# Windowed attention in a decoder layer: 64-query blocks for the second half of a batch, residual sums folded into weights

### What is the reference?

```python
# attention: 16 heads of 128, rotary embedding, causal window of 64
valid = (j > i - WINDOW) & (j <= i)                       # WINDOW = 64
scores = jnp.einsum('bhnd,bhkd->bhnk', q, k) * scale
scores = jnp.where(valid[None, None], scores, -jnp.inf)
att = jax.nn.softmax(scores, axis=-1)
out = jnp.einsum('bhnk,bhkd->bhnd', att, v)
...
# cross attention: mixes the 256 channels of x by a softmax made from ctx (4, 256, 128)
attention = jax.nn.softmax(energy, axis=-1)
x_m = jnp.einsum('bln,bmn->blm', teacher_logits, attention)
...
# feed-forward: dense 256x256 plus a gated low-rank part (8 experts, rank 16, top 2)
return out + LORA_ALPHA * lora
...
x = _layernorm(x + _L0_attn_ref(x, L0_attn_w_qkv, L0_attn_w_o), axis=-1)
x = _layernorm(x + _L0_xattn_ref(x, ctx_1024, ...), axis=-1)
x = _layernorm(x + _L0_ffn_ref(x, L0_ffn_weight, ...), axis=-1)
```

### Which lines change?

Scores: the 128 last queries of a batch are taken as two blocks of 64, each with the 128 keys that its window can reach; the first block's results go to partitions 0 to 63 of the bank, the second's to 64 to 127, and the first block's keys are laid in swapped order. Two transposes instead of three then bring the probabilities round, and the attention product is three matmuls of 128, 64 and 64 columns; a third arrangement of the values, made by two more ScalarE copies of 64 partitions, serves the middle block. Masks, exponentials and scalings handle 128 columns where they handled 192. Residuals: the identity is added to the cross attention's mixing matrix when it is normalised, and to the dense part of the feed-forward's weights once (`add_own`, GpSimd, in the first steps); `add_residual` and `add_dense` are gone, and the identity is loaded with 128 zero columns on each side.

```diff
 S0 = SEQ // 2
-S1 = SEQ - WINDOW
-SW = S0 + S1
+SW = 2 * S0
 FW = DM + EXPERTS + EXPERTS * RANK
...
         masked = sb("masked", [P, 2, SW])
-        probs = sb("probs", [P, 2, S0 + SEQ])
+        probs = sb("probs", [P, 2, SW])
         probs_T = sb("probs_T", [P, 2, SW])
-        vals = sb("vals", [P, 2, 2, 2, 2 * HD])
+        vals = sb("vals", [P, 2, 2, 3, 2 * HD])
         head_hi = sb("head_hi", [P, SLOTS, PAIR], F32R)
...
         mask = sb("mask", [P, SW])
-        ident = sb("ident", [P, P])
+        ident_pad = sb("ident_pad", [P, 3 * P])
+        ident = ident_pad[:, P:2 * P]
         cross_w = sb("cross_w", [P, 2 * CTX + 2])
...
         shift_done, x3_done_act = sem("shift_done"), sem("x3_done_act")
-        ff_ready, ff_copied, base_done, lmax_done, lexp_done, gate_step, lora_done = (
-            sem(n) for n in ("ff_ready", "ff_copied", "base_done", "lmax_done", "lexp_done", "gate_step",
+        ff_ready, ff_copied, own_added, lmax_done, lexp_done, gate_step, lora_done = (
+            sem(n) for n in ("ff_ready", "ff_copied", "own_added", "lmax_done", "lexp_done", "gate_step",
                              "lora_done"))
...
             sp.dma_start(mask[:, :], score_mask).then_inc(tab_in, 16)
-            sp.dma_start(ident[:, :], identity).then_inc(tab_in, 16)
+            sp.dma_start(ident_pad[:, :], identity).then_inc(tab_in, 16)
             load(WO, 0, 0)
...
                     pe.matmul(bank_s[b][:, 0:S0], q[:, o:o + P], k[:, o:o + P], start=True, stop=True)
-                    pe.matmul(bank_s[b][:, S0:SW], q[:, o + P:o + SEQ], k[:, o + WINDOW:o + SEQ],
-                              start=True, stop=True).then_inc(scores_ready, 1)
+                for b in range(2):
+                    o = b * SEQ
+                    third, fourth = o + P, o + P + WINDOW
+                    near = k[:, o + WINDOW:o + P + WINDOW].rearrange("p (a n) -> p a n", a=2)[:, ::-1, :]
+                    pe.matmul(bank_s[b][0:WINDOW, S0:SW], q[:, third:fourth], near,
+                              start=True, stop=True, skip_group_check=True)
+                    pe.matmul(bank_s[b][WINDOW:P, S0:SW], q[:, fourth:o + SEQ], k[:, third:o + SEQ],
+                              start=True, stop=True, skip_group_check=True).then_inc(scores_ready, 1)
             def transposes(it, slot):
...
                     pe.transpose(t[:, 0:P], p[:, 0:P], ident[:, :])
-                    pe.transpose(t[:, P:2 * P], p[:, P:2 * P], ident[:, :])
-                    pe.transpose(t[:, P + WINDOW:SW], p[:, 2 * P:3 * P], ident[:, :]).then_inc(t_ready, 1)
+                    pe.transpose(t[:, P:SW], p[:, P:SW], ident[:, :]).then_inc(t_ready, 1)
             def attend(it, slot):
...
                     v = vals[:, pair, b, :, j * HD:(j + 1) * HD]
-                    pe.matmul(bank_o[:, o:o + P + WINDOW], v[:, 0, :], probs_T[:, b, 0:P + WINDOW],
-                              start=True, stop=False, skip_group_check=True)
-                    pe.matmul(bank_o[:, o + P:o + SEQ], v[:, 1, :], probs_T[:, b, P + WINDOW:SW],
-                              start=False, stop=True, skip_group_check=True).then_inc(o_ready, 1)
-
-            def add_residual(part, bank, stop):
-                return pe.matmul(bank[:, 0:DM], ident[:, :], acc[:, part[0], :], start=False, stop=stop)
+                    third, fourth = P, P + WINDOW
+                    pe.matmul(bank_o[:, o:o + third], v[:, 0, :], probs_T[:, b, 0:third],
+                              start=True, stop=True, skip_group_check=True)
+                    pe.matmul(bank_o[:, o + third:o + fourth], v[:, 2, :], probs_T[:, b, third:fourth],
+                              start=True, stop=True, skip_group_check=True)
+                    pe.matmul(bank_o[:, o + fourth:o + SEQ], v[:, 1, :], probs_T[:, b, fourth:SW],
+                              start=True, stop=True, skip_group_check=True).then_inc(o_ready, 1)
             def last_out_project(part):
...
                         mm = pe.matmul(bank_xm[i][:, m * SEQ:(m + 1) * SEQ], x1_T(part)[:, k, m * P:(m + 1) * P],
-                                       mix_T[:, i // 2, k, :], start=(k == 0),
-                                       stop=(k == KT - 1 and not residual_in_bank(1, part)))
-                if residual_in_bank(1, part):
-                    mm = add_residual(part, bank_xm[i], True)
+                                       mix_T[:, i // 2, k, :], start=(k == 0), stop=(k == KT - 1))
                 mm.then_inc(xm_ready, n)
             def x2_transposes(part):
...
                 if part == B0:
-                    pe.wait_ge(ffn_in, 48)
+                    pe.wait_ge(own_added, 2)
                 for m in range(n):
...
                               start=(k == 0), stop=False)
-                add_residual(part, bank_f[part[0]], False)
             def lora_transposes(part):
...
                     dve.tensor_scalar(probs[:, b, 0:S0], probs[:, b, 0:S0], rinv[:, b, 0:1], None, ALU.mult)
-                    dve.tensor_scalar(probs[:, b, P + WINDOW:], probs[:, b, P + WINDOW:], rinv[:, b, 1:2],
+                    dve.tensor_scalar(probs[:, b, S0:SW], probs[:, b, S0:SW], rinv[:, b, 1:2],
                                       None, ALU.mult).then_inc(probs_done, 1)
             def head_low(it, slot):
...
                 for m in range(2):
-                    last = dve.tensor_scalar(energy[:, b, m, :], energy[:, b, m, :], xinv[:, b, m:m + 1],
-                                             None, ALU.mult)
+                    own = ident_pad[:, (1 - m) * P:(3 - m) * P]
+                    last = dve.scalar_tensor_tensor(energy[:, b, m, :], energy[:, b, m, :], xinv[:, b, m:m + 1],
+                                                    own, ALU.mult, ALU.add)
                 last.then_inc(energy_done, 1)
             def split_x_first():
...
                 dve.wait_ge(xm_ready, end(part))
-                dve.tensor_tensor(rows(part), bank_xm[i][:, 0:n * DM].rearrange("p (m n) -> p m n", m=n),
-                                  rows(part), ALU.add).then_inc(x2_summed, n)
+                dve.tensor_copy(rows(part), bank_xm[i][:, 0:n * DM].rearrange("p (m n) -> p m n", m=n)
+                                ).then_inc(x2_summed, n)
                 dve.wait_ge(x2_summed, end(part))
...
             def ln3_sums(part):
                 i, n = part
-                dve.wait_ge(base_done, end(part))
                 dve.wait_ge(f_ready, end(part))
                 dve.tensor_tensor(rows(part), bank_f[i][:, 0:n * DM].rearrange("p (m n) -> p m n", m=n),
-                                  rows(part), ALU.add).then_inc(x3_summed, n)
+                                  ff(part)[:, :, 0:DM], ALU.add).then_inc(x3_summed, n)
                 dve.wait_ge(x3_summed, end(part))
...
-            for b in range(2):
-                dve.memset(probs[:, b, P:P + WINDOW], 0.0).then_inc(zeroed, 1)
             dve.memset(power[:, :], -0.5).then_inc(zeroed, 1)
...
                                    scale=-1.0, accum_out=rsum[:, b, 0:1])
-                    act.activation(probs[:, b, P + WINDOW:], masked[:, b, S0:SW], ACT.Exp, bias=nmin[:, b, 1:2],
+                    act.activation(probs[:, b, S0:SW], masked[:, b, S0:SW], ACT.Exp, bias=nmin[:, b, 1:2],
                                    scale=-1.0, accum_out=rsum[:, b, 1:2]).then_inc(exp_done, 1)
             def copy_values(it, slot):
...
                 wait(act, o_ready, it, 2 * pair, 2, -4)
-                act.activation(vals[:, pair, b, :, :].rearrange("p m n -> p (m n)"), bank_vy[:, :],
-                               ACT.Copy).then_inc(v_copied, 1)
+                low, high = slice(0, WINDOW), slice(WINDOW, P)
+                act.activation(vals[:, pair, b, 0:2, :].rearrange("p m n -> p (m n)"), bank_vy[:, :], ACT.Copy)
+                act.activation(vals[low, pair, b, 2, :], bank_vy[low, 2 * HD:4 * HD], ACT.Copy)
+                act.activation(vals[high, pair, b, 2, :], bank_vy[high, 0:2 * HD], ACT.Copy).then_inc(v_copied, 1)
             def step(it, slot):
...
                 add_bias(n)
-            act.wait_ge(zeroed, 3)
+            act.wait_ge(zeroed, 1)
             all_steps(act, step)
...
                     inverse_std(1, B0)
-                if last(it, slot, 2):
-                    add_dense(B0)
+                if first(it) and slot == 3:
+                    add_own()
                 if last(it, slot, 3):
...
-            def add_dense(part):
-
-                pool.wait_ge(ff_copied, end(part))
-                pool.tensor_tensor(rows(part), rows(part), ff(part)[:, :, 0:DM],
-                                   ALU.add).then_inc(base_done, part[1])
-
-            pool.wait_ge(zeroed, 3)
+            def add_own():
+
+                pool.wait_ge(ffn_in, 48)
+                pool.wait_ge(tab_in, 64)
+                for k in range(KT):
+                    own = ffn_w[:, k, k * P:(k + 1) * P]
```

(15 more changed lines are left out.)

### Where does the old version spend its time?

One profiled execution on the slowest core, in us unless ns is written; L12 is line 12 of the kernel. 1 busy time (PEld: TensorE's weight loads), 2 busy tenths in 40 slices (PEclk: granted clock), 3 DMA queues, 4 the chain that ended last, 5 costly groups with the idle time before them and its releaser, 6 DMA issues.

```text
span 339.2 us, 7039 instructions
## 1 busy us (share of the span) xinstructions
PE 320.8 (95%) x2048; PEld 287.2 (85%) x2048; DVE 292.0 (86%) x923; ACT 161.1 (47%) x496; POOL 164.5 (49%) x157
## 2 busy tenths in 40 slices
PE   5799799999999999999999999999999999999894
PEld 2579698999999999999999999999998878987772
DVE  0699999899989998999999989998999999978784
ACT  2486554555555555544444444444444335442351
POOL 0647756566656665654444444444446333413433
PEclk9999989999999999999999999999999999999999
DMA  6905202122211121011010110001101000000002
GB/s 209 407 23 154 81 13 64 62 65 63 62 62 62 62 62 62 31 34 31 31 34 31 33 34 32 31 31 31 31 31 33 0 3 0 1 33 3 0 14 79
DMA packets 9926, 17.98 MB, mean 53 GB/s; under 512 B 1200, under 2 KB 2224, under 8 KB 9776
## 3 DMA queue, kind: packets, MB, share of 16 engines
q1 hardware_dynamic: 9904, 17.71, 15.9%
HBM read 16.66 MB, written 1.05 MB: 52 GB/s over the span
## 4 chain that ended last, share of the span: by engine, by line
DVE 57%; issue 20%; ACT 10%; PE 6%; POOL 2%; DMA 2%; DVEq 1%; ACTq 1%; SPq 1%; POOLq 0%
DVE rope L671 12%; DVE rope L669 11%; DVE rope L670 7%; DVE head_lo L694 6%; ACT probs L929 5%; ACT probs L931 5%; DVE masked L679 3%; DMA stage<-w_qk_dram 2%; DVE stats L769 2%; DVE probs L689 2%; DVE acc L701 2%; DVE rinv L686 2%; DVE acc L779 2%; POOL rstd L1127 1%; DVE probs L688 1%
## 5 line engine op out<-in xcount | busy, mean ns | idle before, releaser
L1085 POOL TENSOR_TENSOR qk_lo<-stage,qk_hi 128x512 fp32r<-128x512 f32 x32 | 41.9, 1311 | 68.5 <-ACT qk_hi L911 68.5
L1092 POOL TENSOR_TENSOR qr<-rope 128x512 f32<-128x512 f32 x32 | 40.7, 1272 | 46.1 <-DVE rope L671 46.1
L929 ACT ACTIVATE probs<-masked,nmin 128x128 f32<-128x128 f32 x64 | 25.3, 395 | 69.2 <-DVE nmin L679 69.2
L1092 POOL TENSOR_TENSOR kr<-rope 128x512 f32<-128x512 f32 x32 | 41.3, 1292 | 25.5 <-DVE rope L671 25.5
L938 ACT ACTIVATE vals<-bank_vy 128x512 f32<-128x512 f32 x32 | 19.1, 596 | 55.0 <-PE bank_vy L344 54.7
L344 PE MATMUL bank_vy<-v_hi,x_hi 128*128 (+1 forms) x128 | 36.8, 288 | 0.8 <-DVE acc L701 0.7
L344 PE MATMUL bank_vy<-o_hi,head_hi 128*128 (+1 forms) x122 | 36.9, 302 | 0.0
L344 PE MATMUL bank_vy<-v_hi,x_lo 128*128 (+1 forms) x128 | 36.2, 282 | 0.0
L344 PE MATMUL bank_vy<-v_lo,x_hi 128*128 (+1 forms) x128 | 36.1, 282 | 0.0
L679 DVE CUSTOM_DVE_ANT_0 masked<-bank_s,mask 128x128 f32<-128x128 f32 (+1 forms) x128 | 34.1, 319 | 2.2 <-issue 1.0
L344 PE MATMUL bank_vy<-o_hi,head_lo 128*128 (+1 forms) x122 | 34.4, 282 | 0.0
(11 more groups left out here) (175 smaller groups left out, 967.2 us busy)
## 6 DMA issues: line engine op xcount, KB each, us to landing
stage<-w_qk_dram SPq DMA_DIRECT2D x32, 256.0 KB, 2.7
stage<-w_v_dram SPq DMA_DIRECT2D x8, 256.0 KB, 3.0
stage<-w_o_dram SPq DMA_DIRECT2D x8, 256.0 KB, 2.8
acc<-x_nat_dram SPq DMA_DIRECT2D x1, 1024.0 KB, 7.7
kr<-ctx_T_dram SPq DMA_DIRECT2D x2, 256.0 KB, 3.3
rope<-x_T_dram SPq DMA_DIRECT2D x1, 512.0 KB, 6.3
energy<-x_T_dram SPq DMA_DIRECT2D x1, 512.0 KB, 5.0
out_dram<-acc SPq DMA_DIRECT2D x2, 256.0 KB, 2.5
```

The source lines that it names most:

```text
L929: act.activation(probs[:, b, 0:S0], masked[:, b, 0:S0], ACT.Exp, bias=nmin[:, b, 0:1], scale=-1.0, accum_out=rsum[:, b, 0:1])
L1085: pool.tensor_tensor(weight_part(piece, it, slot, 1), staged(piece), weight_part(piece, it, slot, 0).bitcast(F32), ALU.subtract).then_inc( ...
L1092: pool.tensor_tensor(dst[:, slot % 2, :], rope[:, n, :], rope[:, n + 1, :], ALU.add).then_inc(rotated, 1)
```

### How fast was the old version?

| | |
|---|---|
| median of 3 runs | 341.1 us (340.87 to 341.48) |
| the profiled execution, its span | 341.19 us, 339.2 us |
| PE, PEld busy | 320.8 us (95%), 287.2 us (85%) |
| DVE busy | 292.0 us (86%) |
| ACT, POOL busy | 161.1 us (47%), 164.5 us (49%) |
| chain that ended last, by engine | DVE 57%, issue 20%, ACT 10%, PE 6% |
| mean of a mask and minimum on DVE, 128x128 and 128x192, 100 to 300 us | 286 ns, 352 ns |
| mean of a scaling of the probabilities on DVE, 128x128 and 128x192 | 288 ns, 315 ns |
| mean of a weight load of the attention product, 128x128 fp32 | 190 ns |
| DVE waiting for the exponentials, 60 to 300 us | 11.9 us in 23 waits |
| first projection matmul of two steps that follow each other | starts at 182.40 and 190.91 us |
| mean of the copy of the values on ACT, 128x512 | 596 ns |
| a pair of scalings of the cross attention on DVE, 128x256 (8 of them, 20.3 to 23.1 us) | 0.62 us |

### Faster or slower?

New time over old: 1.041, so slower.

The kernel after takes 355.09 us (354.79 to 355.12), the kernel before, run beside it, 340.99 us: the ratio is 1.041, interval 1.038 to 1.044. The change makes the kernel slower by 14.1 us.

A forecast was written before the change was run, and what follows sets the result against it. The prediction took TensorE and VectorE, both at 8.5 us per step without slack, to bound the loop. From 341.1 us, -4.5 (loop), -1.0 (end), -0.4 (first pair) and +0.4 (start) gave 335.6 us, range 331.5 to 344.

The forecast's parts named there:

- the slow case that was priced: TensorE in the loop: half-width matmuls run serially, weight loads hold 64-column ones at 0.11 us; +0.22 us a step, 346.5 us; slower 0.26.
- just about when TensorE asks for them: ScalarE in each step: two extra half-size copies, estimated at 0.5 us, precede the probabilities' copies, which still end about on time.
- The attention product: TensorE, each step: 192+128 columns become 128+64+64; -0.22 us by columns, nothing or worse if weight loads set the pace.
- The scores: TensorE, each step: 128+192 columns become three times 128, twice; +0.22 us, or 0 and less if half-width matmuls overlap.
- transposes -0.22: TensorE, each step: two transposes fewer at 0.11 us each, -0.22 us.
- -0.15 was forecast: The loop: a likely gain of 0.15 us per step, over some 31 steps -4.5 us.
- VectorE's 0.19 us: VectorE, each step: masks lose 0.13 us, scalings 0.03, and its wait shrinks; in all about -0.19 us.
- a gain needs both: The loop: TensorE and VectorE both go round in 8.5 us per step without slack, so both must get shorter.
- The start: Before the loop: larger identity load and eight VectorE operations with an addition replace scalings; +0.4 us, an estimate.
- The end: After the loop: GpSimd's dense sum, which stretches a VectorE scaling from 0.38 to 1.35 us, goes; -1.0 us.
- the same in the first pair: First pair: the same collision of GpSimd's sum with a VectorE scaling goes; -0.4 us.
- the removed residual matmuls in TensorE bring nothing: At the end: residual matmuls of 0.43 us each lie beside VectorE's and GpSimd's chain; removing them gives about nothing.

### Why was the prediction wrong?

The forecast was 335.6 us, with 331.5 to 344 as its range; measured were 355.09 us, against 340.99 for the kernel before. The direction and the range failed, and even the slow case that was priced, 346.5 us, is 8.6 us short. That case lay above the range's own end of 344 us, and its parts as listed (341.1, 0.22 us in 31 steps, -1.0) give 346.9 us.

**The main cause** of the slowdown is the wait that ScalarE's two additional copies of the values (0.37 and 0.38 us) put into every step. They stand ahead of the copies of the transposed probabilities, and TensorE needs these for the attention product. With the two copies left out and all matmuls kept, the kernel took 344.07 us, so they cost 11.0 of the 14.1 us; put alone into the kernel before, they cost 9.8 us (350.74 us); and moved behind the probabilities' copies in every second step, with nothing removed, they gave 5.3 us back (349.82 us).

**The step that failed** is the forecast that the copies of probabilities would end "just about when TensorE asks for them", with 0.5 us for the two copies. Two things were off. The two copies cost more than their 0.5 us: they moved the probabilities' copies by 0.79 us (from 0.49 to 1.28 us after the start of the values' copy). And the slack had not been worked out, so nothing was subtracted from it. In the run with the two copies put into the kernel before, the first probabilities' copy starts at 185.87 us and takes 0.44 (the median of all in both kernels), and the product starts at 186.45: 0.14 us after its end. In the kernel after it is 0.14 too (190.65 + 0.38 to 191.17). In the kernel before, the product could have started at 187.40 + 0.44 + 0.14 = 187.98 us and it started at 188.38, so the slack was 0.40 us. The shift of 0.79 less the slack of 0.40 gives an estimate of 0.39 us of standing per step. Measured, the product starts 0.31 us later after the scores in most steps and 0.39 in the others, and takes 1.09 us for 1.01; in all the mean step grew by 0.42 (8.50 to 8.92 us). In the kernel after, TensorE could come to the product 0.19 us sooner than before, counted from the last matmul of the values' projection (1.68 us without the two copies, 1.87 in the kernel before), and the wait takes away that gain as well: it is 2.12 us or more, and the step is 9.12 us with the copies and 8.66 without. The slow case of the forecast was made of TensorE's prices alone and did not hold this wait.

**The attention product** was forecast at -0.22 us a step if time goes by columns, and at nothing or worse if the weight load sets the pace: "worse" came true. Where nothing waits, the product of both batches takes 1.36 us in matmuls of 128, 64 and 64 columns, where those of 192 and 128 took 1.02: +0.34. The 192-column matmul of the kernel before cut into 128 and 64, with no column more, cost 0.11 to 0.12 us per batch and 4.6 us in all (345.53 us). A matmul here is two instructions with a weight load each, and one of 64 columns takes 0.17 to 0.22 us to the next, no more than 0.05 less than the 0.22 of 128 columns. The Trainium skill, "TensorE: Matmul & The Clock Gate", section "LDWEIGHTS (loading the stationary operand)", gives a load as its number of columns over 1.2 in ns, so 107 ns for 128. By that an estimate for the cut is 0.10 us: each of the two instructions of 192 columns, 0.165 us, becomes two of 0.107. The 0.11 measured agree, and so do the transposes, which have a load of 128 columns each and start 0.11 us apart (the trace's own records of a load are longer, 0.19 us in the mean, and overlap). That the load is the reason is argued and not shown: no run changes the load alone. A plain limit on how fast instructions can start is unlikely, since the half-width matmuls of the scores start within 0.01 us of each other.

**The scores** were forecast at +0.22 us a step, or 0 and less if the two half-width matmuls (64 queries each, written to the two partition halves of a bank) overlap. They do, fully: four pairs in 0.49 us (starts 190.15 to 190.53 and 0.11 for the last), where eight of 0.11 one after another would be 0.88. Coming into them costs 0.15 us (0.21 from the last full-width matmul to the first pair and 0.16 to the second, for 0.11 each) and going out 0.09, and with that the scores take 1.13 us where nothing waits, as against 1.10 before. The first full-width matmul of the product behind them takes 0.33 us to the next, for 0.22 in the cut above, which is most of the rest of the product's +0.34. The Trainium skill says of tiles that they run concurrently ("TensorE: Matmul & The Clock Gate", section "Part 3: Packing small matmuls — row/col tiling"), and this trace agrees. Sum on TensorE without the wait: transposes -0.22, scores +0.03, product +0.34, together +0.15; measured was 8.66 against 8.50 us, +0.16, where -0.15 was forecast. So even with no wait at all the new matmuls gain nothing, and without the two copies the kernel still took 344.07 us, where 335.6 was forecast.

**VectorE's 0.19 us** were right: with the two copies left out, while TensorE was not yet the limit, three early steps went at 8.27 or 8.28 us, for 8.48 before. (By the table of durations the scalings' part of that is 0.05 us, not 0.03.) But TensorE had been busy for the whole of the stretch, and the forecast said itself that a gain needs both; TensorE did not get shorter.

**The start** was forecast at +0.4 us and measured at +2.7. The additions of the identity take 0.88 us a pair for 0.62, which is 1.0 us for four pairs and so more than the 0.4 by itself; and the first three push the fourth into GpSimd's work, where it takes 2.70 us. With the residual half of the change alone, the attention as before, the kernel took 342.32 us (341.27 for the kernel before beside it), and with the scalings put back in place of the additions 339.75, so the additions are worth 2.6 us. It is the same kind of collision that the forecast had read at the end (1.35 us for a scaling of 0.38 beside a sum on GpSimd) and had credited as removed there.

**The end** was forecast at -1.0, and -0.4 for the same in the first pair: what follows the last `head_hi`, ScalarE's copy of a head, is 1.1 us shorter. In the first pair the gain is 0.7 us (from the 27th `head_hi` to the last, 45.0 for 45.7 us) where the two copies are left out or the attention is as before; in the kernel after it doesn't show (45.7). The residual half without its additions is 1.5 us faster than the kernel before (339.75 against 341.27), 1.4 being the forecast. That the removed residual matmuls in TensorE bring nothing, as forecast, is not shown: no run takes them apart from the removed sum.

### What carries over to other kernels?

An engine that is idle for half of the time can still be on the path in one place of each round: before work is put on it, take from the trace the slack at that place (when the next engine starts, less when its input was there) and subtract the new duration, and where it falls short, try the order first. Columns of a small matmul are not its price: an fp32 one of 64 columns with 128 columns of weights took 0.17 to 0.22 us, one of 128 0.22, so a cut that leaves the columns as they were cost 0.11 us. When an operation is lengthened, look at which work of the other engine the next ones slide into.

### What did the runs show of the hardware?

- Two fp32 matmuls of 64 stationary columns, written to partitions 0 to 63 and 64 to 127 of one bank, start within 0.01 us of each other and run side by side; the following full-width matmul starts 0.20 us after the last pair in place of 0.11, and takes 0.33 us to its next in place of 0.22.
- A VectorE operation with both large inputs in SBUF (scale by a column and add the identity, 128x256) slows down beside a GpSimd operation as a plain scaling does (1.35 us for 0.38 near the end of the kernel before): 2.70 us a pair for 0.88. The Trainium skill, "SBUF — State Buffer", section "SBUF: two separate sides", says that VectorE operations with two SBUF inputs and GpSimd operations reading SBUF take turns on a shared pair of ports, each for a whole instruction; the trace agrees. GpSimd's two operations end at 24.11 and 25.51 us, and the two additions of the pair, 1.30 and 2.70 us after their common start at 23.09 us in the trace, at 24.39 and 25.79, each 0.28 us behind one of them; the pair's excess is 1.8 us.
- ScalarE's copies of 64x256 take 0.37 us and follow each other at that distance, though a 128x512 copy of four times the elements lets the next start after 0.50 us.
